# Casting both halves of the next mask tile ahead of a step's values, in a two-layer graph kernel

## The chip, the cores and the metric

The kernel runs on one core of a Trainium2 chip. Its time is device time in microseconds (us) of that core. TensorE does matmuls and transposes, VectorE and ScalarE the elementwise work, GpSimd and SyncE mostly issue transfers here. Each engine runs its own list of instructions in order and waits on semaphores; a DMA waits for nothing once it has been issued, since its issuing queue has waited for it.

## What is computed

The inputs are `x` (4096 x 512, float32) and a dense 0/1 adjacency `adj` (4096 x 4096, int32, 64 MB). Cut to what matters:

```
# layer 0: 8 attention heads of 64 over the neighbours
h   = relu(layernorm(x))
hw  = (h @ W.T).reshape(n, 8, 64)
e   = leaky_relu(e_src[:, None] + e_dst[None], 0.2)     # e_src, e_dst: hw against a_src, a_dst
e   = where(adj + eye > 0, e, -inf)
x   = x + einsum('ijh,jhd->ihd', softmax(e, axis=1), hw)
# layer 1: mean over the neighbours, then linear layers
h   = relu(layernorm(x))
agg = (adj > 0) @ h / max(degree, 1)
x   = x + relu(concat(h @ W_self + b_self, agg @ W_nb + b_nb) @ W_comb + b_comb)
```

## The kernel before

The program has four blocks, one after another. The first prepares everything, the second is the attention (eight heads, four blocks of 1024 rows), the third normalises and projects, the fourth multiplies by the mask. The change touches the first block alone, which ends at about 441 us of the span.

The first block brings the adjacency from HBM, turns it into a transposed byte mask, and computes `h @ W.T`. The adjacency is cut into 32 tiles of 128 rows, and each tile into two halves of 128 x 2048 integers (1 MB), numbered n = 0 to 63. A half goes through these hands:

- SyncE's `load_half(n)` loads it into `adj_in[:, n % 3]`, one of three buffers. From n = 3 on it waits for the cast of half n - 3, which frees the buffer.
- VectorE's `cast(n)` (L296) waits for that load, and for the transposes of half n - 2, which free `mask[:, n % 2]`, one of two buffers. It writes the half as bf16 zeros and ones. For the half that holds the diagonal it then adds the identity by a maximum (L301), for the other it only increments the semaphore `mask_ready` (L303).
- TensorE's `mask_tile(u)` (L545) waits for `mask_ready` of each half and transposes its 16 blocks of 128 x 128 into PSUM.
- ScalarE's `stage(u)` (L450) copies four groups of eight transposed blocks to the byte mask in SBUF (`mt`, a view of `region`). Each of the first four groups of four tiles is also stored to HBM (L455).

The first eight tiles are transposed while the inputs are still being normalised. Then comes a loop of 24 steps, m = 0 to 23, on three engines at once. In step m TensorE transposes tile 8 + m and then computes one or two products of `h @ W.T`, eight matmuls each (L553): the products t run from 4m//3 to 4(m+1)//3, so that steps come in the pattern one, one, two. VectorE multiplies each product from PSUM by two weightings (`value(t, 0)` and `value(t, 1)`, L377), and computes the low parts of the previous product's values (`rest(t - 1, s)`, L384). ScalarE does `stage` of the tile and then the high parts (`high(t)`, L463 and L467). GpSimd stores two products' parts to HBM after every second product (L246). The last six products carry extra work, the fusing of the weights (L568, L573, L578 on TensorE, L393 on VectorE).

In its step m VectorE also casts the tile that TensorE transposes in step m + 1, halves n and n + 1 with n = 2(9 + m). Product t - 2's values free the PSUM bank of product t. The order in which VectorE does all this is written out by hand, L400 to L415.

Of the kernel before, what the change touches and what calls it, by code (L numbers as in the profile page):

```python
# [43 lines left out]
def build(nc, x, adj, W, a_src, a_dst, W_self, b_self, W_nb, b_nb, W_comb, b_comb, out):  # L44
# [7 lines left out]
    NT = N // P  # L52
# [15 lines left out]
    with whole:  # L68
# [46 lines left out]
        with ExitStack() as ctx:  # L115
# [42 lines left out]
            def slot(n):  # L158
                u = n // 2
                return ORDER[u // TI] * TI + u % TI  # L160
# [27 lines left out]
            with nc.Block() as block:  # L188
# [70 lines left out]
                def _(dve):  # L259
# [31 lines left out]
                    def cast(n):  # L291

                        dve.wait_ge(adj_ld[n % 3], (n // 3 + 1) * 16)
                        if n >= 2:
                            dve.wait_ge(trans_done, 2 * (n - 1))
                        nc.vector.tensor_scalar(mask[:, n % 2], adj_in[:, n % 3], 0.0, None, ALU.is_gt).then_inc(cast_done, 1)  # L296
                        u = slot(n)
                        dve.wait_ge(cast_done, n + 1)
                        if u // TH == n % 2:
                            own = mask[:, n % 2, u % TH * P:(u % TH + 1) * P]  # L300
                            nc.vector.tensor_tensor(own, own, identb[:], ALU.max).then_inc(mask_ready, 1)  # L301
                        else:
                            dve.sem_inc(mask_ready, 1)  # L303
# [65 lines left out]
                    def value(t, s):  # L369

                        dve.wait_ge(h_ps, t + 1)
                        if t == 0:
                            dve.wait_ge(s_out, 16 * NB)
                            dve.wait_ge(exp_done, 4)
                        if t >= 2:
                            dve.wait_ge(lo_ready, 2 * (t - 2) + s + 1)
                        nc.vector.tensor_tensor(val[:, t % 2, s].rearrange("p (h d) -> p h d", h=H),  # L377
                                                PS[:, B_H + t % 2, :].rearrange("p (h d) -> p h d", h=H),
                                                (bp, bm)[s][:, :, t:t + 1].to_broadcast([P, H, D]), ALU.mult).then_inc(val_ready, 1)

                    def rest(t, s):

                        dve.wait_ge(hi_ready, 3 * t + s + 1)
                        nc.vector.scalar_tensor_tensor(out=part(t, s, 1), in0=part(t, s, 0), scalar=-LSCALE,  # L384
                                                       in1=val[:, t % 2, s].rearrange("p (h d) -> p h d", h=H),
                                                       op0=ALU.mult, op1=ALU.add).then_inc(lo_ready, 1)

                    def weight_rest(n):

                        i, m = n // NF, n % NF  # L390
                        dve.wait_ge(fused_copied, n + 1)
                        k = i * FC + m - FC - 1
                        nc.vector.scalar_tensor_tensor(out=w_parts[:, k, 1, :], in0=PS[:, B_F + n % 2, :], scalar=WSCALE,  # L393
                                                       in1=w_parts[:, k, 0, :], op0=ALU.mult, op1=ALU.subtract).then_inc(w_low, 1)
# [5 lines left out]
                    for m in range(NT - MD):  # L400
                        n = 2 * (MD + m + 1)
                        if n < 2 * NT:
                            cast(n)
                        for t in range(4 * m // 3, 4 * (m + 1) // 3):
                            value(t, 0)
                            value(t, 1)
                            if t >= 1:
                                rest(t - 1, 0)
                                rest(t - 1, 1)
                            if t >= FUSE0:  # L410
                                for f in range(3 * (t - FUSE0), 3 * (t - FUSE0) + 3):
                                    if f % NF > FC:
                                        weight_rest(f)
                        if n < 2 * NT:
                            cast(n + 1)  # L415
                    rest(NT - 1, 0)
                    rest(NT - 1, 1)
                    dve.wait_ge(fused_copied, 2 * NF)
# [800 lines left out]
```

## Time and profile before

| | |
|---|---|
| time, median of 3 runs | 2119.61 us (2118.55 to 2122.09) |
| the profiled execution | 2115.39 us |
| its span, first to last instruction | 2113.7 us |
| TensorE (PE) busy | 1908.6 us, 90% |
| VectorE (DVE) busy | 1278.6 us, 60% |
| ScalarE (ACT) busy | 1190.1 us, 56% |
| mean over the span | 141 GB/s |
| mean granted TensorE clock | 0.946 |

The profile is one execution. PE is matmul, PEld the weight loads beside it, DVE VectorE, ACT ScalarE, POOL GpSimd, SP SyncE. A "q" behind a name is that engine's sequencer: `DVEq L303` is the semaphore increment at line 303. "Tenths" are busy shares in 40 equal slices of 52.8 us; PEclk is the clock that TensorE was granted, in tenths of full speed (2.4 GHz; half of it is 1.2 GHz). In a timeline a row merges neighbouring instructions of one form: start, time from the first start to the last end, engine, line, and in brackets the idle time before it with what ended it. GB/s counts what all transfers of the core moved; DMA share is the mean busy share of its 16 DMA engines, which can read slightly over 1 in a short window.

### The profile page before, as it was taken

The page shows a single profiled execution, that of the slowest core. Times are in us where ns is not written, and L with a number is a line of the kernel's source. Part 1 is how long each engine was busy: PE and PEld are TensorE (multiplying, and loading weights), DVE is VectorE, ACT ScalarE, POOL GpSimd, SP SyncE. Part 2 cuts the span into 40 slices and gives each one's busy share as a digit, 9 for nine tenths or more (in the row PEclk, how much of TensorE's full clock was granted, in tenths as well). Part 3 has the DMA queues.
Part 4 walks back from the last instruction along what each step waited for, and adds up shares of the span by engine and source line. Part 5 has one row for each costly group of instructions (what it writes and reads, how often), then busy time and mean ns, then how long its engine had stood idle before and what let it go on. Part 6 is the DMA issues. An engine that isn't in the chain of part 4 may idle for free. (4 is left out here: it accounts for less than half of the span.)

```text
span 2113.7 us, 48797 instructions
## 1 busy us (share of the span) xinstructions
PE 1908.6 (90%) x21288; PEld 1458.3 (69%) x21288; DVE 1278.6 (60%) x1611; ACT 1190.1 (56%) x1508; POOL 43.0 (2%) x72
## 2 busy tenths in 40 slices
PE   5976777869999999999999999977888899999999
PEld 5954444449999999999999999973444344444444
DVE  5245555359999899999999899976663111101111
ACT  2664455459999899989999889954444100000000
POOL 0000000100000000000000000000000000000000
PEclk7578888989999999999999999998999999999999
DMA  6488778454333533334333333335432322222210
GB/s 239 160 302 299 294 269 293 154 238 134 104 109 101 167 109 105 104 128 146 107 106 91 99 106 108 94 137 198 159 114 80 115 100 97 87 99 99 99 60 20
DMA packets 101923, 297.45 MB, mean 141 GB/s; under 512 B 13953, under 2 KB 14209, under 8 KB 91585
## 3 DMA queue, kind: packets, MB, share of 16 engines
q1 hardware_dynamic: 76672, 231.89, 32.4%
q0 software_dynamic: 10192, 39.07, 5.3%
q10 hardware_dynamic: 14960, 25.19, 3.1%
q8 instruction: 61, 1.00, 0.2%
q14 instruction: 38, 0.30, 0.0%
HBM read 227.83 MB, written 68.29 MB: 140 GB/s over the span
## 5 line engine op out<-in xcount | busy, mean ns | idle before, releaser
L853 PE MATMUL PS<-vt,mp 128*128 128x130 f16 (+1 forms) x8192 | 939.6, 221 | 35.4 <-DVE mm L785 23.3
L855 PE MATMUL PS<-vt,mm 128*128 128x130 f16 (+1 forms) x8192 | 939.6, 221 | 0.0
L726 ACT ACTIVATE stp<-srow,bias_j 128x1024 fp8e4<-128x1024 f32 x768 | 805.6, 1143 | 93.1 <-DVE o_sb L822 80.2
L853 PEld LDWEIGHTS PS<-vt,mp 128*128 128x128 fp8e4 x8192 | 805.0, 98 | 38.5 <-issue 38.4
L855 PEld LDWEIGHTS PS<-vt,mm 128*128 128x128 fp8e4 x8192 | 805.2, 98 | 0.0
L779 DVE TENSOR_TENSOR mp<-stp,region 128x1024 int32<-128x1024 int32 x256 | 312.9, 1222 | 62.5 <-PE PS L855 28.2
L785 DVE TENSOR_TENSOR mm<-mp,region 128x1024 int32<-128x1024 int32 x256 | 311.5, 1217 | 0.0
L1178 DVE SCALAR_TENSOR_TENSOR fin<-PS,rdeg,xs 128x512 f32<-128x512 f32 x32 | 24.0, 750 | 401.4 <-PE PS L1164 401.4
L1110 PE MATMUL PS<-fused,h1T 128*128 128x512 f16 x768 | 174.0, 384 | 35.5 <-DVE sf L989 25.6
L1164 PE MATMUL PS<-gh,m1a 128*128 128x512 f16 x512 | 195.5, 382 | 4.5 <-DVEq L1171 4.5
L763 DVE TENSOR_SCALAR stp<-srow,negd_j 128x1024 uint8<-128x1024 f32 x256 | 191.1, 747 | 9.6 <-DMA srow<-s_rows_dram 9.6
L1164 PE MATMUL PS<-gl,m1a 128*128 128x512 f16 x512 | 195.5, 382 | 0.0
L1164 PE MATMUL PS<-gh,region 128*128 128x512 f16 x512 | 194.1, 379 | 0.0
L1164 PE MATMUL PS<-gl,region 128*128 128x512 f16 x512 | 194.0, 379 | 0.0
L1110 PEld LDWEIGHTS PS<-fused,h1T 128*128 128x128 f16 x768 | 73.3, 99 | 126.4 <-DVE sf L989 26.9
L545 PE MATMUL PS<-identb,mask 128*128 128x128 bf16 x1024 | 83.3, 249 | 73.6 <-DVEq L303 47.7
L450 ACT ACTIVATE region<-PS 128x1024 uint8<-128x1024 bf16 x128 | 122.6, 1024 | 29.9 <-PE PS L545 29.4
L545 PEld LDWEIGHTS PS<-identb,mask 128*128 128x128 bf16 x1024 | 74.9, 114 | 91.7 <-DVEq L303 52.2
L296 DVE TENSOR_SCALAR mask<-adj_in 128x2048 bf16<-128x2048 int32 x64 | 78.9, 1233 | 64.5 <-PE PS L545 54.8
L463 ACT ACTIVATE parts<-val 128x512 f16<-128x512 f32 x64 | 37.6, 630 | 113.2 <-DVE val L377 108.4
L553 PE MATMUL PS<-WT,XTb 128*128 128x512 f32 x184 | 100.6, 701 | 0.0
L1164 PEld LDWEIGHTS PS<-gh,m1a 128*128 128x128 fp8e4 x512 | 50.4, 98 | 66.2 <-issue 6.7
(133 smaller groups left out, 1256.2 us busy)
## 6 DMA issues: line engine op xcount, KB each, us to landing
vt<-vals_dram SPq DMA_DIRECT2D x256, 272.0 KB, 2.8
adj_in<-in_adj_dram SPq DMA_DIRECT2D x64, 1024.0 KB, 7.0
vals_dram<-parts POOLq DMA_DIRECT2D x16, 1088.0 KB, 5.9
srow<-s_rows_dram SPq DMA_DIRECT2D x32, 512.0 KB, 4.4
xs<-x_self_dram POOLq DMA_DIRECT2D x32, 512.0 KB, 3.8
maskT_dram<-region ACTq DMA_DIRECT2D x4, 2048.0 KB, 13.0
maskT_dram<-region SPq DMA_DIRECT2D x4, 2048.0 KB, 18.7
attn_dram<-o_sb ACTq DMA_DIRECT2D x32, 256.0 KB, 2.0
```

The source lines that it names most:

```text
L296: nc.vector.tensor_scalar(mask[:, n % 2], adj_in[:, n % 3], 0.0, None, ALU.is_gt).then_inc(cast_done, 1)
L450: nc.scalar.activation(mt[:, place % 4, j0:j0 + 8, ti * P:(ti + 1) * P], bank16(n % 2 * 2 + c, BF16).rearrange("p (j i) -> p j i", j=8), A ...
L545: last = nc.tensor.transpose(bank16(n % 2 * 2 + c, BF16)[:, j * P:(j + 1) * P], mask[:, n % 2, (c * 8 + j) * P:(c * 8 + j + 1) * P], ident ...
L553: last = nc.tensor.matmul(PS[:, B_H + t % 2, :], xt(t)[:, k * P:(k + 1) * P], WT[:, k, :], start=k == 0, stop=k == FC - 1)
L726: last = nc.scalar.activation(stp[:, n % SRING, j, :].bitcast(FP8), srow[:, r % 2, :], ACT.Relu, bias=bias_j[:, h, t:t + 1], scale=BIG, sa ...
L763: nc.vector.tensor_scalar(stp[:, n % SRING, GA, :], srow[:, r % 2, :], negd_j[:, h, t:t + 1], ONE8, ALU.is_gt, ALU.mult).then_inc(dve_step ...
L779: nc.vector.tensor_tensor(words(mp[:, n % RING]), words(stp[:, n % SRING]), mask_words(b, g), ALU.bitwise_and).then_inc(mp_ready, 1)
L785: nc.vector.tensor_tensor(words(mm[:, n % RING]), words(mp[:, n % RING]), mask_words(b, g), ALU.bitwise_xor).then_inc(mm_ready, 1)
L853: nc.tensor.matmul(PS[:, k, 0:n], mp[:, g % RING, j, ks].bitcast(FP8), vt[:, t, 0:n], start=first, stop=not first, skip_group_check=True)
L855: last = nc.tensor.matmul(PS[:, k, VS:VS + n], mm[:, g % RING, j, ks].bitcast(FP8), vt[:, t, VS:VS + n], start=False, stop=True, skip_grou ...
L1110: last = nc.tensor.matmul(PS[:, bank + k % 2, :], h1T[:, k % 2, hp * FC + c, :], w_parts[:, i * FC + c, wp, :], start=c == 0 and hp == wp, ...
L1164: ins = nc.tensor.matmul(PS[:, ti, :], m1_[:, j, ti * P:(ti + 1) * P].bitcast(FP8), g_[:, j, :], start=j == 0 and g_ is gh, stop=j == NT - ...
```

## The change

VectorE's `cast(n + 1)` moves from behind the step's values, rests and weight rests to directly behind `cast(n)`. Nothing is added or left out, and no other engine's list changes.

```diff
                         n = 2 * (MD + m + 1)
                         if n < 2 * NT:
                             cast(n)
+                            cast(n + 1)
                         for t in range(4 * m // 3, 4 * (m + 1) // 3):
                             value(t, 0)
                             value(t, 1)
@@
                                 for f in range(3 * (t - FUSE0), 3 * (t - FUSE0) + 3):
                                     if f % NF > FC:
                                         weight_rest(f)
-                        if n < 2 * NT:
-                            cast(n + 1)
                     rest(NT - 1, 0)
```

## Rows read from the trace of the kernel before

**Rows 1.** The page, part 2: tenths in 40 slices of the span.

```profile
PEclk7578888989999999999999999998999999999999
DMA  6488778454333533334333333335432322222210
```

**Rows 2.** Waits of TensorE, 150.68 to 360.42 us: total, times, longest.

```profile
PE PS L545 <- DVEq L303: 36.4, 13, 2.9
PE PS L545 <- DVE mask L301: 20.2, 7, 3.1
```

**Rows 3.** Waits of TensorE, 360.42 to 437.4 us, same columns.

```profile
PE PS L545 <- DVEq L303: 6.3, 3, 2.9
```

**Rows 4.** Timeline of TensorE over three steps.

```profile
326.90 1.06 PE L545 MATMUL PS<-identb,mask 128*128 128x128 bf16 x16
330.84 1.09 PE L545 MATMUL PS<-identb,mask 128*128 128x128 bf16 x16 [2.88 <-DVEq L303]
331.74 8.78 PE L553 MATMUL PS<-WT,XTb 128*128 128x512 f32 x16
...
360.42 1.06 PE L545 MATMUL PS<-identb,mask 128*128 128x128 bf16 x16
```

**Rows 5.** Timeline of VectorE over the same tile.

```profile
328.31 1.29 DVE L384 SCALAR_TENSOR_TENSOR parts<-parts,val 128x512 f16<-128x512 f16 x2
329.51 1.22 DVE L296 TENSOR_SCALAR mask<-adj_in 128x2048 bf16<-128x2048 int32 x1
330.94 1.23 DVE L296 TENSOR_SCALAR mask<-adj_in 128x2048 bf16<-128x2048 int32 x1 [0.22 <-DVE mask L296]
...
337.13 0.69 DVE L377 TENSOR_TENSOR val<-PS,bp 128x512 f32<-128x512 f32 x1 [4.70 <-PE PS L553]
```

**Rows 6.** Timeline of TensorE where no stall divides the work.

```profile
410.90 1.95 PE L545 MATMUL PS<-identb,mask 128*128 128x128 bf16 x32
412.69 3.65 PE L553 MATMUL PS<-WT,XTb 128*128 128x512 f32 x8
416.18 0.60 PE L568 MATMUL PS<-identf,XTb 128*128 128x128 f32 x4
```

**Rows 7.** Stretches: length, busy PE, PEld, DVE, ACT, POOL; clock, DMA share, GB/s.

```profile
150.68:360.42 209.74, 153.07 (x809) 85.76 (x808) 110.35 (x156) 106.35 (x176) 14.90 (x14) 0.85 0.80 292
360.42:437.40 76.98, 66.93 (x289) 34.58 (x287) 31.17 (x45) 34.20 (x61) 5.82 (x7) 1.00 0.42 150
```

**Rows 8.** The same view in stretches of 10 us, three of the fullest.

```profile
230.00:240.00 10.00, 7.88 (x29) 4.18 (x30) 5.06 (x8) 4.75 (x8) 0.00 (x0) 0.83 1.01 423
...
310.00:320.00 10.00, 7.13 (x40) 4.16 (x40) 5.07 (x8) 5.12 (x9) 0.13 (x1) 0.83 1.01 352
320.00:330.00 10.00, 7.13 (x40) 4.09 (x40) 5.12 (x8) 5.12 (x9) 1.19 (x1) 0.83 0.99 385
```

**Rows 9.** The same view, one microsecond just after two loads were issued.

```profile
280.00:281.00 1.00, 1.00 (x6) 0.52 (x4) 0.64 (x2) 1.00 (x2) 0.00 (x0) 1.00 0.95 180
```

**Rows 10.** Loads of adjacency halves in three short windows: issue times, issue to landing.

```profile
L197 SPq DMA_DIRECT2D adj_in<-in_adj_dram x2: 327/328/328, 297.3 to 298.7; - x2
DMA to landing us min/median/max: 5.3/6.3/7.3
...
L197 SPq DMA_DIRECT2D adj_in<-in_adj_dram x2: 327/328/328, 310.7 to 312.2; - x2
DMA to landing us min/median/max: 9.3/10.4/11.4
...
L197 SPq DMA_DIRECT2D adj_in<-in_adj_dram x1: 327/327/327, 146.8 to 146.8; - x1
DMA to landing us min/median/max: 14.1/14.1/14.1
```

**Rows 11.** The page, part 6: issues, KB each, median us to landing.

```profile
adj_in<-in_adj_dram SPq DMA_DIRECT2D x64, 1024.0 KB, 7.0
vals_dram<-parts POOLq DMA_DIRECT2D x16, 1088.0 KB, 5.9
```

## The prediction, made before the changed kernel ran

> **What bounds the kernel now.** I began with the slices of the page [rows 1]. TensorE's clock reads 9 almost everywhere after the first 450 us or so, and 8 in most of slices 3 to 8, the stretch in which the changed loop runs; the DMA digits there are the highest of the kernel. So something stops TensorE again and again there, and transfers are dense. The waits name it. From the start of tile 9 (step 1, 150.68 us) to the start of tile 28 (step 20, 360.42 us) TensorE stood 36.4 + 20.2 = 56.6 us at the transposes, 20 times, up to 3.1 us each, always for VectorE's line 301 or 303, that is for a cast [rows 2]. In the four steps that follow it waited 6.3 us more in this way [rows 3].
>
> The two timelines show which cast. TensorE transposes the first half of a tile at 326.90, stands 2.88 us, and transposes the second at 330.84 [rows 4]. VectorE in the meantime finishes its rests (328.31), casts the half that TensorE wants at 329.51 (this is `cast(n + 1)` of the old step), casts the first half of the next tile at 330.94, and then stands 4.70 us until the next product is there [rows 5]. So the second cast sits behind values that wait for the product, while VectorE has a hole in front of those values. TensorE pays twice: the 2.9 us, and a slower clock afterwards. The two products behind that stall took 8.78 us [rows 4], where one product at full clock takes 416.18 - 412.69 = 3.49 us [rows 6]. The mean granted clock of the stretch is 0.85, and 1.00 in the stretch behind it [rows 7].
>
> **What the change moves.** One instruction of 1.22 us with its increment or its maximum moves into the hole of 4.70 us [rows 5]; no cast is added. Are its conditions met there? It needs the transposes of half n - 1, the second half of the tile that TensorE has just done; those stand in front of the very product that the values wait for, so this wait ends earlier than the one that follows it anyway. It needs its load. And it now stands in front of `value(t)`: two values, two rests, ScalarE's `high(t)`, GpSimd's store and TensorE's product t + 2 are queued behind it, and wait if the load is late. As long as the loads come, the cast ends about 3.4 us ahead of the product (4.70 - 1.22) and delays nobody; were there no hole, it would cost 1.22 us a step on VectorE, 23 us in 19 steps. SyncE's next load comes free earlier as well, right after the first cast plus 1.43 us. No queue's order changes.
>
> **Without any limit from the transfers** TensorE would run through. A tile of 32 transposes takes 412.69 - 410.90 = 1.79 us there (it is followed at once by other work; its row shows the modelled 1.95) [rows 6]; I keep 1.8. Steps 1 to 19 hold 19 tiles and 25 products: 19 x 1.8 + 25 x 3.49 = 34 + 87 = 121 us, in place of 209.7. VectorE's 110 us and ScalarE's 106 us of busy time in that stretch [rows 7] also fit below that, barely. So TensorE's stall alone could give back 89 us, 57 of them as waiting and the other 32 mostly as clock.
>
> **But the transfers don't fit in 121 us.** The stretch moved 292 GB/s x 209.74 us = 61.2 MB [rows 7]: 38 halves of 1 MB, a store of two products' parts (1088 KB, [rows 11]) for every second product, two mask stores, and weights. None of it goes away. In 121 us this would be 506 GB/s, and the fullest 10 us reach 423 [rows 8]. So the DMA takes TensorE's place as the bound of steps 1 to 19, and the question is the rate that it keeps up. Bounds: the best row gives 61.2 / 0.423 = 145 us. The DMA share, 0.80 x 209.74, gives 168 us if busy time doesn't shrink at all. It should shrink somewhat: right after loads are issued into an empty queue a microsecond reads 0.95 busy at 180 GB/s [rows 9], and with steps closer together fewer loads start from empty. On the other hand the mixed window with stores and weights reads 352 GB/s at full share [rows 8], 174 us. I take 380 GB/s, next to the middle row (385 in the window with one store and adjacency loads, which is the usual mix): 61.2 / 0.38 = 161 us. In a step with two products TensorE alone needs 1.8 + 2 x 3.49 = 8.8 us, where two halves and a store (3.2 MB) need 8.4 us at this rate, so the DMA idles 0.4 us in each of some six of them: 163 us.
>
> The Trainium skill ("DMA: Bandwidth & Descriptors", section Specifications) gives about 358 GB/s as what HBM allows one core, under a fabric limit of 435. By the lower figure the stretch would take an estimated 171 us, and the total would come out near 2075 us. The trace has 10 us windows of 423 and 385, above that figure, and one of 352 that would fit it [rows 8].
>
> **The depth of the ring is a second limit.** With the casts adjacent, the load of half n + 3 (the second half of the next tile) is issued when `cast(n)` ends, 1.22 us after it began, and its own cast begins 1.43 us behind the first cast of the next step. So a step can't be shorter than the landing time of that load less some 0.2 us. The first load of a pair took 5.3 us alone and 9.3 us beside a store and weights [rows 10]. In the pattern of three steps two have a store beside them. With 6.3 for the step without (5.3, and 1 us of overlap with the load before it), about 8.2 for the one-product step with a store, and 8.9 for the two-product step, three steps are 23.4 us, against 33.5 now (360.42 - 326.90, [rows 4]). 19 steps are 6.33 such patterns: 148 us, and the two mask stores and the weights (some 6 MB, 16 us at 380 GB/s) bring it to 164. That is the same number by another way, so I keep 163.
>
> **Sum.** Steps 1 to 19: 209.7 - 163 = 46.7 us gained. Steps 20 to 23 have a DMA share of 0.42 [rows 7] and weights to fuse, so loads are no limit, and TensorE gets its 6.3 us back [rows 3]; what is late next there is ScalarE's copy of fused weights, which doesn't change. Everything after the first block is the same work at its own pace, shifted. Step 0 is DMA-bound at its end either way (a load of 14.1 us issued at 146.8, [rows 10]): nothing. In all 53 us, on the profiled execution 2115.4 - 53 = 2062. That execution lies 4.2 us (0.2%) under the median of the runs, so the forecast for the median is 2119.6 - 53 = 2066.6, say **2067 us**.
>
> **Rivals.**
> *TensorE becomes the bound after all.* 121 us in place of 209.7, and 6.3: 95 us gained, 2025 us. It needs 506 GB/s, which no row shows. 0.04. Between it and the forecast lies the best rate, 145 us, 71 gained, 2049 us; I count this into the forecast's case.
> *Landing time, not rate, sets the steps.* If loads beside a store take the 9.3 to 11.4 us of the middle pair [rows 10] and the others 7 (the median, [rows 11]), three steps take 10.2 + 7 + 10.2 = 27.4 us, 19 steps 174, and with two mask stores at 14.1 us some 8 more, 182. Gained 28 + 6 = 34 us: 2086 us. For it speaks that three buffers are few once both casts come together; against it, that loads closer together overlap each other's start. 0.20.
> *Nothing comes of it.* If the moved cast's load were seldom there in the hole, the cast would end where it ends now, and so would the step: 2120 us. In the rows the second load of a pair lands 7.3 us after its issue [rows 10] and would be needed a step later, over 8 us; so only a much slower ring does this. 0.06.
> *Slower.* A late load now holds the values behind it, and with them products, high parts and stores. This costs from the point where the mean landing time of the second halves' loads passes 209.74 / 19 + 0.2 = 11.2 us. At the 14.1 us of [rows 10] each step would take 13.9 us, 264 us in all, 54 more than now, less 6: 2168 us. That landing time is the longest of the loop, of a load issued with two others just ahead of it, where most take half of it. 0.04.
>
> **How the numbers follow.** The forecast's case (a rate between 423 and 352 GB/s, 2049 to 2079 us) has 0.63, the rest as above, and 0.03 is left for small gains in between (2100 to 2115). A range of 2044 to 2092 holds the forecast's case and most of the landing-time case, about 0.8. About 0.2%, 4 us, is what can be told from no change here: faster by more 0.90, the same 0.06, slower 0.04.
>
> **What would show it.** Right: the waits of TensorE at line 545 fall from 57 us to some 20 or less by then, with VectorE's casts in turn waiting for adj_in loads, a wait that is seen once in this loop now; the tile that starts at 360.42 now starts near 314; the loop's DMA share goes to 0.95 or more at 370 to 390 GB/s; TensorE's clock in the loop is nearer to 1; landing times rise above the median of 7.0. Wrong: a share well under 0.9 with waits on loads (landing time, too few buffers), a wait of TensorE on ScalarE's stage copies, or a later block that gives time back.

## The result, and the profile after

The changed kernel takes 2069.6 us (median of 4 runs, 2066.1 to 2073.1), against 2119.9 for the one before: a ratio of 0.976, 95% interval 0.974 to 0.978, or 50.3 us less. The forecast was 2067. The profiled execution has a span of 2068.0 us where it was 2113.7. Five more runs of the same kernel on another occasion gave 2069.5.

Where the 45.7 us between the two spans lie, by the starts of the same tiles on TensorE (tile 9 begins step 1, tile 28 step 20):

| stretch | before | after | gained | forecast |
|---|---|---|---|---|
| start to tile 9 | 150.7 | 153.6 | -2.9 | 0 |
| tile 9 to tile 28 ("the loop") | 209.7 | 159.9 | 49.9 | 46.7 |
| tile 28 to the last fused product | 77.0 | 77.1 | -0.1 | 6.3 |
| the rest | 1676.3 | 1677.4 | -1.1 | 0 |

The slices of the page of the changed kernel, against [rows 1]: in slices 4 to 6 the DMA stands at 9, and TensorE's clock has lost its eights there.

```profile
PEclk9879999899999999999999999989999999999999
DMA  7379996363334433353323333363422322222210
```

The loop and the stretch behind it in the view by stretches (columns as in [rows 7]):

```profile
153.62:313.49 159.87, 135.75 (x810) 77.62 (x808) 110.89 (x157) 102.93 (x176) 14.90 (x14) 0.91 0.98 383
313.49:390.60 77.11, 68.23 (x289) 35.58 (x287) 29.87 (x44) 33.97 (x62) 5.82 (x7) 0.96 0.41 155
```

The share of the DMA went from 0.80 to 0.98, its rate from 292 to 383 GB/s, over the same 61 MB. TensorE's busy time fell by 17 us (153 to 136) though it does the same work, while its clock rose from 0.85 to 0.91. The other 33 us are waiting. In the second stretch the clock fell from 1.00 to 0.96, and nothing was gained.

The waits of TensorE in the loop, against 56.6 us in [rows 2]:

```profile
PE PS L544 <- ACT region L449: 11.1, 10, 5.0
PE PS L544 <- DVE mask L301: 8.8, 5, 3.4
PE PS L544 <- DVEq L303: 3.7, 3, 1.7
```

Waits on casts are down to 12.5 us (8.8 + 3.7). The first row is new: TensorE now waits for ScalarE to empty a PSUM bank, 11.1 us in all. VectorE and ScalarE in the same stretch:

```profile
DVE mask L296 <- DMA adj_in<-in_adj_dram: 35.8, 15, 4.8
DVE parts L384 <- ACT parts L462: 7.4, 4, 4.4
```

```profile
ACT parts L462 <- DMA vals_dram<-parts: 34.6, 9, 10.4
ACT parts L462 <- DVE val L377: 23.8, 9, 7.3
```

Both wait for the DMA now: VectorE's casts for loads (36 us; 5 before), and ScalarE's high parts for stores of the parts buffer that they want to overwrite (35 us; 5 before). The last is a wait that the prediction named nowhere in ScalarE's list.

VectorE over two steps, to be laid beside [rows 5]:

```profile
256.19 0.69 DVE L377 TENSOR_TENSOR val<-PS,bp 128x512 f32<-128x512 f32 x1 [0.21 <-DVE mask L296]
256.80 0.68 DVE L377 TENSOR_TENSOR val<-PS,bm 128x512 f32<-128x512 f32 x1
257.40 1.28 DVE L384 SCALAR_TENSOR_TENSOR parts<-parts,val 128x512 f16<-128x512 f16 x2
258.60 1.22 DVE L296 TENSOR_SCALAR mask<-adj_in 128x2048 bf16<-128x2048 int32 x1
259.85 0.22 DVE L301 TENSOR_TENSOR mask<-mask,identb 128x128 bf16<-128x128 bf16 x1
261.18 1.23 DVE L296 TENSOR_SCALAR mask<-adj_in 128x2048 bf16<-128x2048 int32 x1 [1.10 <-DMA adj_in<-in_adj_dram]
262.62 0.69 DVE L377 TENSOR_TENSOR val<-PS,bp 128x512 f32<-128x512 f32 x1 [0.21 <-DVE mask L296]
```

The hole of 4.7 us ahead of the values is gone; the second cast waits 1.1 us for its load, and the values follow at once. This step with one product, from 256.2 to 262.6, is 6.4 us long where such a step took 10; over the whole loop a step now takes 159.9 / 19 = 8.4 us where it took 11.0.

### The profile page after: what moved, and what is told of

It is laid out like the page before. It is cut to its first block and busy times, and to the rows that moved or that the text cites. A ratio compares the mean times of both kernels' runs of the same rounds, so it can differ in the third digit from the quotient of the medians.

```text
span 2068.0 us, 48797 instructions
## 1 busy us (share of the span) xinstructions
PE 1896.7 (92%) x21288; PEld 1454.6 (70%) x21288; DVE 1277.9 (62%) x1611; ACT 1186.6 (57%) x1508; POOL 43.0 (2%) x72
## 5 line engine op out<-in xcount | busy, mean ns | idle before, releaser
L1109 PEld LDWEIGHTS PS<-fused,h1T 128*128 128x128 f16 x768 | 73.3, 99 | 126.2 <-DVE sf L988 26.7
L1163 PEld LDWEIGHTS PS<-gl,m1a 128*128 128x128 fp8e4 x512 | 50.4, 98 | 61.4 <-issue 1.9
L1062 ACT ACTIVATE gh<-PS 128x512 f16<-128x512 f32 x32 | 19.1, 597 | 129.5 <-PE PS L1109 129.5
```

Source lines behind the costliest of these rows:

```text
L1109: last = nc.tensor.matmul(PS[:, bank + k % 2, :], h1T[:, k % 2, hp * FC + c, :], w_parts[:, i * FC + c, wp, :], start=c == 0 and hp == wp, ...
L1163: ins = nc.tensor.matmul(PS[:, ti, :], m1_[:, j, ti * P:(ti + 1) * P].bitcast(FP8), g_[:, j, :], start=j == 0 and g_ is gh, stop=j == NT - ...
```

## The experiments

The kernels were measured in four groups, each with runs of the old kernel beside it, whose median was 2119.9, 2118.8, 2119.2 and 2121.0 us in the four; a ratio is taken against the old kernel of the same group. "Loop" is always tile 9 to tile 28 in that kernel's profile, which is one execution and lies up to 4 us from the median; the times are medians. Differences of less than some 4 us between two kernels of the table are not told apart here.

| kernel | total, us | ratio to before (95%) | loop, us | loop GB/s | clock |
|---|---|---|---|---|---|
| before | 2119.9 | | 209.7 | 292 | 0.85 |
| changed | 2069.6 | 0.976 (0.974 to 0.978) | 159.9 | 383 | 0.91 |
| changed, once more | 2069.5 | 0.977 (0.975 to 0.979) | 159.8 | 379 | 0.90 |
| old order, half loads | 2117.8 | 1.000 (0.999 to 1.001) | 207.4 | 195 | 0.86 |
| changed, half loads | 2038.0 | 0.963 (0.961 to 0.965) | 134.7 | 294 | 0.99 |
| half loads, 3 parts buffers | 2035.6 | 0.959 (0.957 to 0.962) | 134.0 | 293 | 0.97 |
| cast moved half the way | 2070.1 | 0.976 (0.975 to 0.978) | 164.6 | 370 | 0.95 |
| 2 adjacency buffers | 2083.3 | 0.982 (0.981 to 0.984) | 173.2 | 342 | 0.90 |
| 4 adjacency buffers | 2072.5 | 0.979 (0.977 to 0.980) | 163.9 | 373 | 0.91 |
| 3 parts buffers | 2062.8 | 0.974 (0.972 to 0.975) | 152.0 | 392 | 0.94 |
| stores by SyncE | 2070.8 | 0.977 (0.976 to 0.979) | 163.7 | 370 | 0.94 |
| both, parts from pair 5 | 2057.8 | 0.971 (0.970 to 0.973) | 156.5 | 393 | 0.93 |
| both, parts from pair 2 | 2057.9 | 0.971 (0.969 to 0.972) | 151.2 | 403 | 0.97 |

### Less to move

Is it the amount of data that holds the new loop, and did it matter to the old one? From half 18 on a load brings half of its columns, in both orders:

```diff
-                        sp.dma_start(adj_in[:, n % 3], adj[u * P:(u + 1) * P, n % 2 * HALF:(n % 2 + 1) * HALF])...
+                        c = HALF if n < 18 else HALF // 2
+                        sp.dma_start(adj_in[:, n % 3, 0:c], adj[u * P:(u + 1) * P, n % 2 * HALF:n % 2 * HALF + c])...
```

> The changed order, but from half 18 on a load brings only the first 1024 of its 2048 columns (512 KB in place of 1 MB), so about 20 of the loop's 61 MB are left out and the rest of each half keeps older columns; every other instruction stays. Theory (the transfers' rate bounds the loop of the changed kernel): 41 MB need 108 us at 380 GB/s, so TensorE's 121 us bound the loop (tile 9 to tile 28), 160 us become 121 to 128, total 2030 to 2038 us, TensorE waits under 5 us. Rival 1 (something on the engines, such as ScalarE's or VectorE's order, bounds it): stays at 2065 to 2070. Rival 2 (landing time of the loads): falls too, but TensorE keeps over 10 us of waits on casts.

> The old order with the same loads of 512 KB from half 18 on (the same 20 MB left out). Theory (the second cast's place bounds the old loop, transfers don't): no gain but for the loads that were late in step 1, 2112 to 2120 us, with TensorE still waiting some 56 us on casts. Rival (transfers also slowed the old loop): under 2100 us.

The old order gained nothing (1.000, 0.999 to 1.001). Its loop moved 40 MB in place of 61 and was 2.4 us shorter, and TensorE waited as before:

```profile
PE PS L546 <- DVEq L304: 34.6, 12, 2.9
PE PS L546 <- DVE mask L302: 20.4, 7, 3.1
```

The new order gained another 31.6 us, to 2038.0, at the upper edge of what the theory gave. So the transfers did not bound the old loop, and they do bound the new one. Two details missed: this loop was 134.7 us, not the 121 to 128 expected, and TensorE still waited 10.3 us in it, 7.7 of them on casts, where the theory had under 5 and the landing-time rival over 10. Smaller loads also land sooner (a median of 4.8 us in the old order, where it was 7.1), so this experiment alone doesn't tell rate from landing time. Both points are taken up again below.

### Half the move

The stall has two parts, the wait and the slow clock behind it. With the cast behind the first pair of values, TensorE should wait 1.7 us a tile in place of 2.9:

```diff
                             value(t, 0)
                             value(t, 1)
+                            if t == 4 * m // 3 and n < 2 * NT:
+                                cast(n + 1)
...
-                        if n < 2 * NT:
-                            cast(n + 1)
```

> The old kernel with the second cast moved only half the way: behind the first pair of values of the step, ahead of the rests. TensorE then waits for two values and one cast, 1.2 + 1.4 less the 0.9 us of its own first half, some 1.7 us a tile where it was 2.9, and after waits of 1.7 us the old trace shows the full clock. Theory (the transfers' rate takes over as soon as TensorE leaves room): TensorE alone would need 121 + 19 x 1.7 = 153 us for the loop, less than the 160 that the transfers need, so nearly the whole gain is there: 2070 to 2082 us. Rival (the gain goes with the waiting that is taken away): 1.2 of 2.9 us and the clock, about 24 + 24 = 48 at most, or 24 without the clock: 2095 us.

2070.1 us: the same total as the full move, with TensorE still waiting 19.6 us on casts, 1.9 us at most each:

```profile
PE PS L545 <- ACT region L450: 14.2, 10, 6.6
PE PS L545 <- DVE mask L301: 10.1, 6, 1.9
PE PS L545 <- DVEq L303: 9.5, 8, 1.7
```

Its loop is 4.7 us longer than that of the full move (164.6), but the stretch behind it is 5.1 us shorter (72.0 against 77.1), since there the late store that is found further below does not occur. In the loop TensorE waits longer in all (33.8 us against 24.0) and is busy for less time (130.7 against 135.8), at a clock of 0.95 against 0.91; no run shows why the clock is higher here. The rival, 2095 us, is out: the gain does not go with the distance that the cast is moved. With a DMA share of 0.95 in this loop it ends near where the transfers take over, but that the two totals are equal to half a microsecond is partly chance.

### The depth of the rings

The prediction had two ways to the same 163 us: a rate of 380 GB/s, or landing times in a ring of three buffers. Rings of two and of four tell them apart. The fourth buffer, 8 KB a partition, doesn't fit beside the others; it lies in tiles of x transposed whose products are done, from half 26 to half 57. The ring of two begins at half 20.

```diff
+            adj_d = fused[:, 0:4, :].bitcast(I32).rearrange("p a f -> p (a f)")
...
-                        if n >= 3:
-                            sp.wait_ge(cast_done, n - 2)
+                        if n == 26:
+                            sp.wait_ge(h_ps, 4)
+                        elif n >= 3:
+                            sp.wait_ge(cast_done, held(n) + 1)     # held(n) = n - 4 for 27 <= n < 58, else n - 3
```

> The changed order with a fourth buffer for adjacency halves from half 26 to half 57 (four x-transposed tiles whose products are done), everything else the same. Theory (the rate bounds the loop): more loads in flight land later each, the loop stays within 3 us, 2066 to 2071 us. Rival (with three buffers the landing time of a load sets the step): TensorE's 12 us of waits on casts go, total 2056 to 2061 us. Against both: with four loads in flight the stores land later still and ScalarE's waits grow: 2072 to 2080.

> The changed order with two adjacency buffers from half 20 on. The step is now bound by landing time: a load is issued when the cast two halves before it ends and is wanted one step later, so a step lasts its landing time plus 1.3 us: 8.6 for a load without a store beside it (7.3), about 11 beside a store, three steps 30 to 31 us, the loop 190 to 200: 2100 to 2112 us. The slower-than-before rival (values held behind a late second cast) would show as over 2120 us. If the rate alone counted, it would stay at 2070.

With two buffers the kernel took 2083.3 us, neither the 2100 to 2112 of landing times nor the 2070 of the rate alone. The loads landed sooner: their median from issue to landing in the loop and behind it was 6.6 us with two buffers, 8.5 with three, 9.5 with four (over the 34 loads into the three old buffers; 8 into the fourth had 8.6). A landing time is no constant that a ring has to cover, it grows with what is in flight. Two buffers do cost 14 us: the DMA share falls to 0.93. Values held behind a late cast never brought it near the time before, so the slower rival has nothing for it: even here, where casts wait for loads 27 times between 150 and 395 us, 67 us in all, the kernel is 36 us faster than the old one.

With four buffers it took 2072.5 us, 3 us more than with three, which is within what can't be told apart. It is the number of the third possibility in the expectation, that later stores take back what the buffer gives, and the waits fit it. TensorE's waits on casts in the loop fell from 12.5 to about 5 us, and its waits on ScalarE rose from 11.1 to 25.9. ScalarE's waits on stores from 150 to 395 us rose from 40.1 to 50.6:

```profile
PE PS L560 <- ACT region L465: 25.9, 14, 9.9
```

```profile
ACT parts L478 <- DMA vals_dram<-parts: 50.6, 9, 12.2
```

With more loads in flight the stores land later: their median went from 8.3 to 13.3 us. So the next question was what the stores cost.

### The stores of parts

ScalarE's `high(t)` overwrites the parts buffer of two pairs earlier and waits for its store. The third buffer (8.5 KB a partition, again in finished tiles of x) serves pairs 2, 5, 8 and 11:

```diff
+            parts_c = fused[:, 0:5, :].bitcast(FP16)...[:, 0:2 * H * VALW]...
+            def place(q):
+                return q % 3 if q < 12 else q % 2
...
-                        if t >= 4:
-                            act.wait_ge(vals_out[t // 2 % 2], 16 * (t // 4))
+                        if turn(t // 2):
+                            act.wait_ge(vals_out[place(t // 2)], 16 * turn(t // 2))
```

> The changed order with a third buffer for the parts that GpSimd stores (pairs 2, 5, 8 and 11 use five buffers of x-transposed tiles whose products are done), so that ScalarE waits for a store three pairs back, not two. In the changed kernel ScalarE waited 40 us for stores to land, and one such wait stood ahead of the weight fusing. Theory (the rate bounds the loop; only the wait ahead of the fusing costs time): the loop stays at 158 to 161 us, the stretch behind it loses 5 us, total 2062 to 2066. Rival (ScalarE's waits cost time in the loop as well): TensorE's 11 us of waits on ScalarE's stage copies go too, total 2052 to 2058.

2062.8 us, 6.8 less than the changed kernel. The total is what the theory gave, but not for its reason: in the profile, which is of its fastest execution (2059.6), the loop fell to 152.0 us, so ScalarE's waits had cost time in the loop as well, up to 8 us, and the stretch behind it took 73.3 in place of 77.1. TensorE's waits for PSUM banks are gone from the loop, while those on casts rose from 12.5 to 18.3 us:

```profile
PE PS L563 <- DVEq L320: 12.5, 7, 3.6
PE PS L563 <- DVE mask L318: 5.8, 6, 3.1
```

Are the stores late because they are in another queue than the loads? This kernel lets SyncE issue them (12 of 16), each behind the two loads that its step sets free:

```diff
                     for n in range(2 * MD + 2, 2 * NT):
                         load_half(n)
+                        if n in SP_STORE:
+                            q = SP_STORE[n]
+                            sp.wait_ge(lo_ready, 4 * (q + 1))
+                            sp.wait_ge(hi_ready, 6 * (q + 1))
+                            sp.dma_start(vals[:, :, 2 * q:2 * q + 2, :]..., parts[:, q % 2])...
```

> The changed order with the stores of parts 1 to 12 or so issued by SyncE, behind the two loads that the same step's casts set free, in place of GpSimd. In the changed kernel every second store landed after 13 to 22 us. Theory A (a store in a queue of its own with small packets is starved by the loads of the other queue): in the loads' own queue it lands in its turn, 7 to 10 us, ScalarE's 40 us of waits on stores fall below 10, the total is that of the kernel with three parts buffers, 2060 to 2066. Rival B (landing time follows the load of the DMA alone): still 13 us and more, 2066 to 2072. Rival C (SyncE now waits for parts ahead of its next loads): 2075 to 2085.

ScalarE's waits on stores fell to 11.6 us in the loop, near the under 10 of theory A, yet the time stayed at 2070.8, which is rival B's number. The longest landing of a store went from 22.4 to 14.8 us, the median hardly (8.3 to 8.2). VectorE paid for it, with 52.6 us of waiting for loads in place of 35.8:

```profile
DVE mask L318 <- DMA adj_in<-in_adj_dram: 52.6, 16, 8.3
```

Here the queue of the stores decided who waits, and the total didn't move. SyncE itself now stood 24.8 us, 11 times, waiting for parts with loads behind them in its list; how much of VectorE's longer waiting comes from that was not separated, so the queue alone isn't tested by this run.

### Both buffers, and the floor

> The changed order with both a third parts buffer (pairs 5, 8, 11) and a fourth adjacency buffer (halves 26 to 57). The fourth adjacency buffer alone cost 3 us while ScalarE's waits on stores grew from 40 to 51 us. Theory (the rate bounds the loop): with the stores' wait bridged it is as the third parts buffer alone, 2060 to 2066. Rival (the ring's depth bounds the loop and the stores had only hidden it): TensorE's waits on casts fall under 5 us, 2045 to 2056.

> Both extra buffers again, placed so that the third parts buffer serves from pair 2 on (five tiles of x transposed, as in the kernel with three parts buffers) and the fourth adjacency buffer from half 36 on (four others). In the kernel before this one with both, the parts buffer came at pair 5 only, and ScalarE lost 21 us in two waits for stores, TensorE 17 us behind them. If these waits cost time: 2048 to 2055 us. If the rate of the transfers has the last word (its loop of 156 us and the 152 us of the kernel with three parts buffers are the same thing): 2056 to 2060.

The first kernel puts the fourth adjacency buffer in tiles 0 to 3 and the third parts buffer in tiles 4 to 8, from pair 5; the second the parts buffer in tiles 0 to 4, from pair 2, and the adjacency buffer in tiles 5 to 8, from half 36. Edits are those of the two kernels above with other numbers. Both took 2058 us (2057.8, 2057.9), 12 us under the changed kernel and the shortest with all of the data. The first missed both of its ranges: it lies under the 2060 to 2066 of the rate and above the 2045 to 2056 of the ring. Against the third parts buffer alone (2062.8) the fourth adjacency buffer brought 5 us, with intervals that just overlap, so once the stores are out of the way the ring's depth may be worth a few microseconds. The second came out in the range of the rate. The wait that it was made to shorten fell (TensorE on ScalarE's stage copies from 17.2 to 5.9 us) without the total moving, while its waits on casts in the loop rose from 8.7 to 15.5 us. The DMA in its loop:

```profile
153.60:304.82 151.22, 128.64 (x809) 72.94 (x808) 113.11 (x161) 101.80 (x174) 15.29 (x18) 0.97 1.00 403
```

It is busy throughout at 403 GB/s. The DMA has no idle time left in it, so only a higher rate or fewer bytes would shorten it. Whether another order of the transfers gives a higher rate was not tried. For the floor of TensorE:

> The changed order, third parts buffer, and loads of 512 KB from half 18 on (20 MB of the adjacency left out, as before). Theory: with transfers light and no store in ScalarE's way, TensorE is all that is left: the loop takes 121 to 126 us (134.7 with two parts buffers), total 2024 to 2030 us. Rival (another limit between the engines, at about 134 us): 2036 to 2040.

The rival's number came, or nearly: 2035.6 us, just under its 2036 to 2040, with a loop of 134.0. But no new limit between the engines is seen: TensorE is busy for 125.4 of the 134.0 us, at a clock of 0.97, and its waits in this loop are the rest:

```profile
PE PS L564 <- DVEq L321: 5.0, 4, 2.0
PE PS L564 <- DVE mask L319: 3.5, 4, 1.7
```

These are casts again. In the whole of the block VectorE still waits 15.6 us for loads here, six times. The 121 us of the prediction would need every load in time and the full clock: 4.4 of the missing 13 us are busy time, 8.6 waiting.

## Why the prediction held, and where it did not

**What bounds the old loop**: the second cast behind the values, not the transfers. Held: a third less to move changed nothing (1.000). The stall had two prices, as it said; 33 us of the loop's gain are waiting and 17 us busy time of TensorE at a higher clock.

**The moved cast fits in the hole.** Held in the timeline, but with its load as the limit: 15 waits of casts on loads in the loop, up to 4.8 us, which the prediction had as a sign of being right.

**The transfers take TensorE's place.** Held: share 0.98, 383 GB/s where 380 was taken, tile 28 at 313.5 us where it said near 314, though the 2.9 us by which tile 9 began later are in that number. A third less to move gave 31.6 us more. The loop took 159.9 us against 163 forecast. The clock rose to 0.91, and the loads' median landing time from 7.1 to 8.5 us, as forecast. But one of the signs of being wrong came too: TensorE waits on ScalarE's stage copies (11.1 us), and with them its waits at the transposes are 23.6 us, not some 20 or less. The third parts buffer took these waits away, so they come from stores that land late: the transfers again, by a path that the prediction didn't have.

**380 GB/s as the rate of the DMA.** The number was right, its meaning only in part. It is the rate with ScalarE held up by stores now and then; without that the loop runs at 392 to 403 GB/s and takes 151 to 152 us (its window then holds 59.6 and 60.9 MB, not quite the 61.2). So up to 8 of the 160 us were no limit of the rate, and that 380 came out was partly luck: it was read off one window of 10 us, and the held-up ScalarE brought the mean down to it. The Trainium skill ("DMA: Bandwidth & Descriptors", section Specifications) puts what HBM allows one core at about 358 GB/s; by it the loop would have taken an estimated 171 us. The measurement decides against it: the changed kernel ran at 383 GB/s for 160 us, and the second kernel with both buffers at 403 for 151 us.

**The ring as a second limit with the same answer.** This step failed. It treated landing times (6.3, 8.2 and 8.9 us a step, made from 5.3 and 9.3) as fixed prices and got 164 us from them by adding. By the same kind of arithmetic a ring of two had to cost at least 30 us and cost 14, since its loads landed sooner. That two ways gave the same number was no confirmation.

**The four last steps give back 6.3 us.** This failed: they gave nothing. The waits on casts are gone there, but TensorE's waits on ScalarE's copies grew from 3.7 to 8.9 us, the longest from 1.9 to 7.0, which is 5.2 of the 6.3, and its busy time grew by 1.3 us (a clock of 0.96 where it was 1.00). The prediction had "ScalarE's copy of fused weights, which doesn't change" as late next. TensorE waits for exactly that copy (L475), but in ScalarE's list it stands behind the high parts of product 26, and those wait for a store that GpSimd issued at 309.95 and that landed 15.0 us later:

```profile
315.76 3.74 ACT L449 ACTIVATE region<-PS 128x1024 uint8<-128x1024 bf16 x4
324.93 1.15 ACT L462 ACTIVATE parts<-val 128x512 f16<-128x512 f32 x2 [5.42 <-DMA vals_dram<-parts]
325.98 0.36 ACT L466 ACTIVATE parts<-den 128x16 f16<-128x16 f16 x2
326.19 1.06 ACT L475 ACTIVATE XTb<-PS 128x512 f32<-128x512 f32 x2
```

```profile
PE PS L567 <- ACT XTb L475: 8.9, 2, 7.0
```

In the kernels with both buffers this wait is back at 1.9 us, as it was before the change. In the kernel with half the move it is so too, and there the stretch took 72.0 us, 5.0 less than before: most of the forecast 6.3 comes if no store is late.

**The rivals.** TensorE as the bound (2025): not with these bytes; with a third less it came near (2036). Landing time setting the steps (2086): no at this size; a DMA share of 0.98 leaves it no room in this loop, and the fourth buffer brought at most 5 us. Nothing (2120) and slower (2168): no.

**The sum.** 53 forecast, 50.3 measured between the medians, 45.7 between the profiles. The loop gave 3.2 more than forecast and the end 6.4 less, so it is partly luck that the median came within 3 us of the forecast: two misses offset each other. The profiled execution took 2069.7 where 2062 was forecast. The 2.9 us of the first stretch don't come from the moved casts: the tile ahead of tile 9, whose casts stay where they were, already starts 3.2 us later (146.75 against 143.58). The start of tile 9 lay between 148.5 and 156.3 us in the 13 profiles, at 156.0 in the old order with half loads and at 151.4 in the changed kernel's second profile, where the loop was 159.8 us. What moves it was not followed.

## What to carry to other kernels

When a stall is removed, add up what the freed stretch must still move, over the time it would take: 61 MB in 121 us told before the run that only half of the 89 us could come. Then walk the list of every engine for waits on transfers that have slack today, stores that free a buffer among them, since a DMA that goes from 0.80 to 0.98 busy takes that slack away. And once the next bound decides, the exact place of the repair matters less: moving the cast half the way brought the same total here, with a loop 4.7 us longer and 5.1 us less behind it.

## What the runs showed of the hardware

Landing times depended on what was in flight: the same 1 MB load took a median of 6.6, 8.5 and 9.5 us with two, three and four buffers. Stores from GpSimd's queue, issued while loads were in flight, suffered most: up to 22.4 us for 1.1 MB that landed in 5.1 us behind the last load, and from 8.3 to 13.3 us in the median when one more load was allowed in flight. So a buffer added to a loop whose casts wait for loads brought nothing by itself (2072.5 us against 2069.6), while the stores landed later.
